# Register reads in batches of eight and result loads split by expert rank, in a one-core transformer block with eight experts

## What was changed

On SyncE and TensorE a helper reads up to eight entries of a table with one call, where one entry was read for each tile. SyncE reads the first eight row numbers ahead of its wait for the scatter, the eight rows of the pads in one call, and tiles 8 to 15 ahead of the waits for fills, pads and scatter. TensorE reads the eight columns of tiles 0 to 7 behind the first tile's transpose, and those of tiles 8 to 15, 16 to 23, 24 to 31 and 32 to 38 at the head of the iterations 8, 16, 24 and 32. The range check of each value stays. The final loads are cut by rank: SyncE loads rank 0 of all four chunks, ScalarE's queue rank 1, in pieces of half the size; TensorE waits for both halves of a chunk.

```diff
-        def yab_chunk(c):
-            return yab[:, :, c * TC:(c + 1) * TC, :].rearrange("p k n d -> p k (n d)")
-
-        def y_chunk(c):
-            src = y_dram[0:TOPK * T, :].rearrange("(k p n) d -> p k n d", k=TOPK, p=P)
-            return src[:, :, c * TC:(c + 1) * TC, :].rearrange("p k n d -> p k (n d)")
+        def yab_chunk(c, k):
+            return yab[:, k, c * TC:(c + 1) * TC, :].rearrange("p n d -> p (n d)")
+
+        def y_chunk(c, k):
+            src = y_dram[k * T:(k + 1) * T, :].rearrange("(p n) d -> p n d", p=P)
+            return src[:, c * TC:(c + 1) * TC, :].rearrange("p n d -> p (n d)")
...
-            def load_tile(i, u):
-                r = sp.value_load(row_of[0:1, bass.ds(i, 1)], min_val=0, max_val=XS_ROWS - P)
+            def values(t, n0, n1, most):
+                return nc.values_load_multi_w_load_instructions(t[0:1, n0:n1], engines=[mybir.EngineType.SP], min_val=0,
+                                                                max_val=most)[1]
+
+            def load_tile(r, u):
                 sp.dma_start(xs[:, u, :], xs_dram[bass.ds(r, P), :]).then_inc(xs_in[u], 16)
 
             sp.wait_ge(s["table_ready"], 1)
+            row = values(row_of, 0, UNROLL, XS_ROWS - P)
             sp.wait_ge(routed[0], 16 * TOPK * TC * EARLY_CHUNKS)
             for u in range(UNROLL):
-                load_tile(u, u)
+                load_tile(row[u], u)
 
 
             sp.wait_ge(s["padrow_ready"], 1)
+            pad = values(padrow, 0, E, E * REGION - P)
             for e in range(E):
-                r = sp.value_load(padrow[0:1, e:e + 1], min_val=0, max_val=E * REGION - P)
-                sp.dma_start(xs_dram[bass.ds(r, P), :], fill[:, e, :]).then_inc(s["pads_out"], 16)
+                sp.dma_start(xs_dram[bass.ds(pad[e], P), :], fill[:, e, :]).then_inc(s["pads_out"], 16)
             sp.wait_ge(s["table_ready"], 2)
+            row = values(row_of, UNROLL, 2 * UNROLL, XS_ROWS - P)
             sp.wait_ge(s["fill_out"], 16)
             sp.wait_ge(s["pads_out"], 16 * E)
             sp.wait_ge(routed[1], 16 * TOPK * TC * (CH - EARLY_CHUNKS))
             for i in range(UNROLL, TILES):
+                if i % UNROLL == 0 and i > UNROLL:
+                    row = values(row_of, i, min(i + UNROLL, TILES), XS_ROWS - P)
                 sp.wait_ge(ys_out[i % UNROLL], i // UNROLL * 16)
-                load_tile(i, i % UNROLL)
+                load_tile(row[i % UNROLL], i % UNROLL)
 
             for u in range(UNROLL):
                 sp.wait_ge(ys_out[u], 16 * len(range(u, TILES, UNROLL)))
-            for c in range(0, CH, 2):
-                sp.dma_start(yab_chunk(c), y_chunk(c)).then_inc(y_in[c], 16)
+            for c in range(CH):
+                sp.dma_start(yab_chunk(c, 0), y_chunk(c, 0)).then_inc(y_in[c], 16)
...
-            for c in range(1, CH, 2):
-                act.dma_start(yab_chunk(c), y_chunk(c)).then_inc(y_in[c], 16)
+            for c in range(CH):
+                act.dma_start(yab_chunk(c, 1), y_chunk(c, 1)).then_inc(y_in[c], 16)
...
-            def column_of(i):
-                return pe.value_load(wcol_of[0:1, bass.ds(i, 1)], min_val=0, max_val=(E - 1) * F)
+            def columns(i0, i1):
+                return nc.values_load_multi_w_load_instructions(wcol_of[0:1, i0:i1], engines=[mybir.EngineType.PE],
+                                                                min_val=0, max_val=(E - 1) * F)[1]
...
                     turn_xs(c, filled)
-                    if c < UNROLL:
-                        if c == 0:
-                            pe.wait_ge(s["table_ready"], 1)
-                        cols[c] = column_of(c)
+                    if c == 0:
+                        pe.wait_ge(s["table_ready"], 1)
+                        cols = columns(0, UNROLL)
...
             pe.wait_ge(s["table_ready"], 2)
-            cols[UNROLL] = column_of(UNROLL)
             for i in range(UNROLL, TILES + 2):
+                if i < TILES and i % UNROLL == 0:
+                    cols += columns(i, min(i + UNROLL, TILES))
...
-                if i + 1 < TILES:
-                    cols[i + 1] = column_of(i + 1)
                 third(i - 2, cols[i - 2])
...
-                pe.wait_ge(y_in[c], 16)
+                pe.wait_ge(y_in[c], 16 * TOPK)
```

More of the change, by code:

```diff
@@ L661, in third @@
                 mm.then_inc(s["o_psum"], 1)
-            cols = {}
             for stage, c in PE_ORDER:
```

## The computation

```python
# x: (2048, 128) after attention, dense feed-forward and layer norms
logits = x @ gate_w
mult, sel = _sparse_mixer_routing(logits)            # two experts for each token, with weights
w = jnp.sum(mult[:, :, None] * (sel[:, :, None] == jnp.arange(E)[None, None, :]), axis=1)
h = jax.nn.silu(jnp.einsum('th,ehf->etf', x, w1)) * jnp.einsum('th,ehf->etf', x, w3)
out = jnp.einsum('etf,efh,te->th', h, w2, w)
return _layernorm(x + out)
```

## Baseline

| what | value |
|---|---|
| time, median of 3 runs | 243.59 us (243.54 to 244.34) |
| profiled execution, its own time | 243.48 us |
| its span | 241.7 us |
| TensorE (PE) busy | 215.9 us, 89% |
| VectorE (DVE) busy | 136.1 us, 56% |
| ScalarE (ACT) busy | 122.1 us, 51% |
| GpSimd (POOL) busy | 84.6 us, 35% |
| chain that ended last | PE 62%, DVE 9%, DMA 9%, issue 6%, POOL 6% |

### Its profile

How to read it: one execution, slowest core, us unless ns; L and a number is a source line. 1 busy time by engine, 2 the same in 40 slices (tenths; PEclk the granted TensorE clock), 3 DMA queues, 4 the chain that set the end, 5 groups by cost and what they waited for, 6 DMA issues and landing times.

```text
span 241.7 us, 4938 instructions
## 1 busy us (share of the span) xinstructions
PE 215.9 (89%) x1402; PEld 180.7 (75%) x1402; DVE 136.1 (56%) x512; ACT 122.1 (51%) x255; POOL 84.6 (35%) x92
## 2 busy tenths in 40 slices
PE   0789998999989987899979999999999999999780
PEld 0677697586858786777758888888888888878480
DVE  3066979966683879387423653334444433437583
ACT  2137767758787344743524444554444445453053
POOL 8080800000027671777751333333333333333000
PEclk9999999999999988999997999999999999999997
DMA  6989970000001111423321111111121111001913
GB/s 130 231 269 387 322 205 0 3 1 0 3 7 50 47 55 38 103 62 101 100 74 40 56 45 46 44 45 48 44 56 58 46 44 44 24 22 41 322 51 143
DMA packets 19240, 20.56 MB, mean 85 GB/s; under 512 B 2912, under 2 KB 13152, under 8 KB 19216
## 3 DMA queue, kind: packets, MB, share of 16 engines
q1 hardware_dynamic: 15568, 14.06, 20.3%
q0 software_dynamic: 2528, 4.96, 6.6%
q10 hardware_dynamic: 1120, 1.25, 1.5%
HBM read 13.52 MB, written 6.73 MB: 84 GB/s over the span
## 4 chain that ended last, share of the span: by engine, by line
PE 62%; DVE 9%; DMA 9%; issue 6%; POOL 6%; ACT 4%; ACTq 1%; SPq 0%; DVEq 0%; POOLq 0%
PE bank L659 12%; PE bank L596 6%; PE bank L598 6%; PE bank L597 6%; PE bank L730 6%; PE bank L647 6%; POOL routed_rows L840 6%; PE bank L719 4%; DMA bq<-in_L_attn_bq 3%; PE bank L809 3%; PE bank L559 2%; DMA yab<-routed_results 2%; DMA routed_results<-xbo,xs 2%; PE bank L728 2%; ACT rows L476 2%
## 5 line engine op out<-in xcount | busy, mean ns | idle before, releaser
L847 POOL DMA_INDIRECT routed_results<-xbo,xs x39 | 37.7, 967 | 65.6 <-DVE xbo L1043 63.9
L840 POOL DMA_INDIRECT routed_rows<-rows,dest x32 | 31.3, 978 | 57.1 <-DVE dest L1110 48.6
L659 PE MATMUL bank<-ew,xbo 128*128 x312 | 42.1, 278 | 0.8 <-DVE xbo L1043 0.6
L436 ACT ACTIVATE qT<-bank 128x512 f32<-128x512 f32 x39 | 23.4, 599 | 35.8 <-PE bank L598 34.5
L659 PEld LDWEIGHTS bank<-ew,xbo 128*128 128x128 f32 x312 | 38.6, 194 | 2.4 <-issue 2.2
L596 PE MATMUL bank<-ew_high,xs_high 128*128 x78 | 37.4, 479 | 1.5 <-DVE xs_low L1030 0.8
L1030 DVE TENSOR_TENSOR xs_low<-bank,xs_high 128x128 fp32r<-128x128 f32 x39 | 11.4, 291 | 39.3 <-PE bank L598 32.3
L442 ACT COPY xbo<-bank 128x512 f32<-128x512 f32 x39 | 22.8, 585 | 20.0 <-PE bank L647 18.7
L598 PE MATMUL bank<-ew_high,xs_low 128*128 x78 | 31.1, 398 | 0.0
L597 PE MATMUL bank<-ew_low,xs_high 128*128 x78 | 30.9, 396 | 0.0
L1039 DVE TENSOR_TENSOR qT<-qT,bank 128x512 f32<-128x512 f32 x39 | 26.4, 679 | 5.1 <-PE bank L598 4.8
(11 more groups left out here) (174 smaller groups left out, 345.8 us busy)
## 6 DMA issues: line engine op xcount, KB each, us to landing
ew<-in_L_ffn_w SPq DMA_DIRECT2D x2, 2048.0 KB, 11.1
xs<-routed_rows SPq DMA_DIRECT2D x39, 65.0 KB, 1.9
x<-in_L_attn_x SPq DMA_DIRECT2D x4, 256.0 KB, 7.0
yab<-routed_results SPq DMA_DIRECT2D x2, 512.0 KB, 6.5
yab<-routed_results ACTq DMA_DIRECT2D x2, 512.0 KB, 7.0
out<-fin SPq DMA_DIRECT2D x4, 256.0 KB, 2.5
routed_results<-xbo,xs POOLq DMA_INDIRECT x39, 2.3
routed_rows<-fill SPq DMA_DIRECT2D x8, 65.0 KB
```

Source lines behind the costliest of these rows:

```text
L436: nc.scalar.activation(sil[:, i % 2, :], a_bank(i)[:, :], ACT.Silu).then_inc(s["sil_done"], 1)
L659: mm = nc.tensor.matmul(out_rows, hidT[:, b, f * P:(f + 1) * P], ew[2][:, bass.ds(wcol + f * D, D)], start=(f == 0), stop=(f == FC - 1))
L840: nc.gpsimd.indirect_dma_start(xs_dram[:, :], bass.IndirectOffsetOnAxis(dest[:, n, k:k + 1], 0), rows[:, n, k, :], None).then_inc(routed[c ...
L847: nc.gpsimd.indirect_dma_start(y_dram[:, :], bass.IndirectOffsetOnAxis(xs[:, u, D:D + 1].bitcast(I32), 0), ys[:, u % YS, :], None).then_in ...
```

## On the chip

The kernel now needs 3.0% more time.

The changed kernel took 251.57 us (median of 4 runs, 249.3 to 254.26), the kernel before 243.56 us in the same comparison. The ratio is 1.0304, with a 95% interval of 1.0213 to 1.0396: about 8 us slower. The execution shown here had a span of 249.3 us beside 241.7 us before.

What follows compares the result with a forecast made beforehand. TensorE was taken to bound tiles 8 to 38. The terms -1.4 (end), -0.6 and +1.5 (tile 8) and +0.5 (tiles 16, 24, 32) came to about nothing: 243.1 us, 8 times in 10 between 241.2 and 246.0.

Steps and rivals of the forecast that it cites:

- Batches at tiles 16, 24 and 32: TensorE at the head of these tiles: its queue is about 2.0 us ahead, so about 0.2 us each is lost.
- Tile 0: TensorE's batch of columns at the first tile: it should vanish in waits, at no cost.
- Tile 8: Between transpose and first product: the batch runs past by about 1.5 us, less 0.6 won by SyncE's earlier register read.
- The end: Result loads before the mix: by halves, chunk 0 lands about 1.5 us earlier, of which 1.4 us is counted as won.
- The strongest way to the other side: TensorE's eight reads run singly, 4 us a batch, stalling four places: about 248 us; slower by over 0.5% had chance 0.26.

## Afterwards

### Why the prediction was wrong

The prediction took the change to be about neutral, 243.1 us with 241.2 to 246.0 as its range; it was 251.57 us, slower by 3.04% (interval 2.13% to 3.96%).

**The main cause, which the runs show:** the range checks of eight weight columns stand in a row on TensorE's queue, and five such batches leave the array idle. A batch is one read of 0.59 us and eight checks 0.29 us apart, 2.8 us in all at tile 24, while the queue is only 1.8 us ahead of the array: for that long the array has work that was handed out before, and then it stands still. With columns read one for each tile again and all else changed, the kernel took 241.98 us (ratio 0.9973); with the batches as the only change 253.89 us (1.0499); with the batches kept and their checks left out 241.22 us (0.989); with the checks kept in rows of four 243.2 us (1.0025).

Against the prediction's terms, which came to about nothing, the 7.60 us between the two traces are: 1.04 us more ahead of tile 8, 0.76 at tile 8 (1.66 for 1.5 - 0.6), 4.48 behind it (4.98 for 0.5) and 1.32 at the end (-0.08 for -1.4).

**Batches at tiles 16, 24 and 32: mechanism right, size wrong.** The prediction weighed the queue's store, the time by which TensorE's queue is ahead of the array, against the batch's length, but put the length at 2.2 to 2.5 us, the store at 2.0 us, and so the loss at 0.2 us a tile, 0.5 us in all; its own figures give 0.2 to 0.5 us a tile, and it took the lower end. Measured: 1.29 to 1.60 us of idle time at each of the three, and 4.98 us in all with the slower first products behind them. The estimate was built from a single read of 0.31 us and 0.25 us a check; the read of eight took about twice as long, the checks were 0.29 us apart, the first product came 0.3 us behind the last of them, and the store was 1.8 us. As the loss is a small difference of two large times, errors of a few tenths in each multiplied it. This mis-sized term is the largest error.

**Tile 0: the step failed.** The prediction said that the batch read here for the first eight tiles would vanish in waits. A part of it did, as TensorE had waited 1.02 us here before. But the batch began at 95.9 us, the last of its checks at 99.0 us, and the next matrix work started at 99.05 us in place of 97.49 us. By the last product ahead of tile 8's transpose the delay was 1.97 us (125.71 for 123.74 us); 0.93 us of that fell into time in which TensorE had waited for tile 8's load, so tile 8's transpose came 1.04 us late. In between, from 98.5 to 102.6 us, the changed kernel was granted 0.58 of full clock speed, mostly the lower of the two levels (1.2 GHz), where the kernel before had all of it (2.4 GHz). That the idle time ahead of it brought this about is not shown: the kernel with single reads, without that idle time, has a mean of 0.86 from 94 to 118 us, where the changed kernel has 0.93 and the kernel before 1.00.

**Tile 8: about right, but its gain was not there.** The batch was to run about 1.5 us past the old time of the first product, less 0.6 us won because SyncE reads the row number ahead of its wait. The way from the transpose to the first product became 1.66 us longer. The 0.6 us could not be won, because TensorE itself came to the transpose late. The gain on SyncE's side is real: with the checks of TensorE's columns left out, the load of tile 8 was issued 0.23 us after the store that it waits for had landed, in place of 0.81 us before.

**The end: the step failed.** Loading the results by halves (rank 0 on SyncE's queue, rank 1 on ScalarE's) was to bring chunk 0, the first quarter of the tokens, 1.5 us sooner and the end 1.4 us. In the changed kernel the mix still waited 1.57 us for chunk 0 (1.54 us before), and the time behind the tiles is shorter by only 0.08 us; the mix began 0.45 us sooner after the loads' issue, and the last store, for which the loads wait, landed 0.47 us more slowly in that trace (2.71 for 2.24 us). With the loads by rank as the only change the kernel took 242.43 us against 242.66 (ratio 1.0, 0.9958 to 1.0043): the mix began 0.86 us sooner after the loads' issue, then waited 0.72 us in its middle for chunk 2, and ended as long after the issue as before. All chunks together are the same 2 MB; the sum counted the first landing and not the third. The prediction also had chunk 0 land together with chunk 1; in the trace of the kernel before it landed 4.9 us after its issue and chunk 1 5.8 us after its own. Why chunk 0 gained less than estimated was not tried; with the loads by rank as the only change the halves on ScalarE's queue landed later than those on SyncE's (median 6.6 and 5.2 us after issue).

**The strongest way to the other side**, as the prediction named it, was eight reads one after another at 0.5 us each, 4 us a batch, for 248 us. Its sum was off: 2 us at each of four places less 2 us are 6 us more, 249.6 us. The side and the stalls were right and the reason was wrong: one read fetched all eight, and the checks behind it were what stood in a row. That its time lies near the measured one is therefore luck.

### What to carry to other kernels

On the queue that feeds the busy TensorE, the longest uninterrupted row of register work counted here, not its total: the same 39 checked columns showed no cost clear of the noise when read one or four at a time, and cost about 8 us eight at a time. Read from the trace how far the queue is ahead of the engine, and keep each row of reads and checks below it (1.5 us against 1.8 us in the rows of four), or drop checks that the data cannot fail. When a load is split so that its first part comes sooner, follow the consumer to its last part as well.

### What the runs showed of the hardware

A joint register read on TensorE's queue took hardly longer for four values than for one: 0.31 us for one, 0.33 us for four, 0.59 us or more for eight (0.78 us at tile 0; 1.07 us for the seven of the last batch). The checks of a batch were not merged: each value has its own, 0.146 us and a short assertion, 0.29 us from one to the next. So a batch of four checked values is about 0.33 + 4 x 0.29 = 1.5 us, an estimate from these numbers, of which the reading itself is a fifth; the batch of four whose read began at 138.3 us had its last check at 139.9 us.
